# Four-layer block in fp32: cross-attention weights loaded in halves, layer-norm statistics in smaller groups, activation tables asked for ahead

### What is the reference?

```python
x = x + tanh(g_xattn[0]) * L0_xattn(layernorm(x), ctx, ...)  # 16 heads of 16, softmax, biases
x = x + tanh(g_ffn[0])   * L0_ffn(layernorm(x), ...)         # top-1 of 8 experts, inner width 512
x = x + tanh(g_xattn[1]) * L1_xattn(layernorm(x), ctx, ...)  # 16 heads of 16, RMS norm of q and k
x = x + tanh(g_ffn[1])   * L1_ffn(layernorm(x), ...)         # 16 causal heads of 128, then a
                                                             # mixture of 16 experts (top 6) and a shared one
```

### What was edited?

- The weights of a cross-attention lie in two halves, loaded apart with a semaphore each. For the first one, half 0 holds K and Q, half 1 holds V and O. The product V of batch 0 moves behind the scores of batch 0.
- x comes in three parts (batches 0 and 1, 2 and 3, 4 to 7), the first as the first transfer of all. Statistics follow the parts; those of batches 4 to 7 are taken one a step inside the pipeline, each with a reciprocal square root of its own on GpSimd. VectorE, not GpSimd, normalises batches 0 and 1. Constants for the routing move from VectorE's start to GpSimd in step 2.
- Before the second cross-attention the norms come in groups (0, 1), (2, 3), (4 to 7). Batches 0 and 1 are normalised right behind the addition of batch 3. The addition of batch 7 and the statistics of the last group move behind both halves of the softmax of batch 0.
- ScalarE runs a one-column Exp before the second cross-attention's steps, and a one-column Silu before the final mixture's steps.
- `fill` shrinks from 24 to 10 products at the start and from 10 to 4 before the second cross-attention.

```diff
-            load(0)
-            sp.dma_start(WX[0][:, :, :], wx_d[0]).then_inc(wx_in[0], 16)
+            rows(0)
             sp.dma_start(cols[:, :, :].rearrange("p a c -> p (a c)"), col_d).then_inc(col_in, 16)
+            load(0)
+            weights(0, 0)
+            sp.dma_start(gates[:, :], gate_d.partition_broadcast(P)).then_inc(gate_in, 16)
+            rows(1)
+            weights(0, 1)
             sp.dma_start(vecs[:, 0:2, :].rearrange("p a d -> p (a d)"), vec_d[0:2 * D].partition_broadcast(P)).then_inc(vec_in, 16)
-            for b in range(1, CTX):
-                load(b)
+            load(1)
+            load(2)
+            load(3)
+            rows(2)
...
-                fill(24, 0)
+                fill(10, 0)
...
+                    if n == -1:
+                        pe.wait_ge(wx_in[0][1], 16)
+                        rows("V", 0, m_.cT[0])
...
-            fill(10, 7)
+            fill(4, 7)
...
                 key_columns(act, MOST, B)
+
+                nc.scalar.activation(warm[:, 0:1], mhalf[:, 0:1], ACT.Exp)
...
+            nc.scalar.activation(warm[:, 1:2], mhalf[:, 1:2], ACT.Silu)
             for half in range(2):
                 for c in range(C):
                     act.wait_ge(s.t_done, C * half + c + 1)
...
+        X_PARTS = [(0, FIRST), (FIRST, EARLY), (EARLY, B)]
...
                 for n in steps():
                     if has(n + 1):
                         softmax(n + 1, 0)
+                    if n == -1:
+                        values(0)
...
                     if has(n):
                         normalise(n)
+                    if n + EARLY in range(EARLY, B):
+                        rest_of_rows(n + EARLY)
...
                 if has(n + 1):
                     softmax(n + 1, 1)
+                if n == -1:
+                    rest_of_rows()
...
             for n in range(B):
+                if not L and n + 3 in range(EARLY, B):
+                    power(pool, "ln1", n + 3)
+                if not L and n == 2:
+                    routing_constants()
+                if L and n == 1:
+                    power(pool, "ln3", EARLY)
...
                 if b == FIRST:
                     keys_power(MOST, B, 2)
-                if b == FIRST + 2:
+                if b == FIRST + 1:
                     power(pool, "ln3")
+                if b == FIRST + 3:
+                    power(pool, "ln3", FIRST)
...
+            def row_stats(part):
+                b0, b1 = X_PARTS[part]
+                dve.wait_ge(x_in[part], 16)
+                for b in range(b0, b1):
+                    i = v.bn_stats(st[:, b, :], X[:, b, :])
+                ch.link(i)
+                moments(ch, b0, b1)
+
+            def row_stats_of(b):
+                dve.wait_ge(x_in[2], 16)
+                ch.link(v.bn_stats(st[:, b, :], X[:, b, :]))
+                moments(ch, b, b + 1)
+
+            row_stats(0)
...
+            powered(dve, "ln1")
+            for b in range(FIRST):
+                ln_scale(xb0.xn[b][:, :], X[:, b, :], b).then_inc(xs[0].ln_done, 1)
...
+            row_stats(1)
...
-            for b in range(B):
+            for b in range(B - 1):
                 add_experts(dve, ch, b)
                 if b == FIRST - 1:
                     moments(ch, 0, FIRST)
                     normalise_keys(dve, MOST, B, 2)
-                if b >= B - FIRST:
+                if b == EARLY - 1:
+                    moments(ch, FIRST, EARLY)
                     powered(dve, "ln3")
-                    ln_scale(xb1.xn[b - B + FIRST][:, :], X[:, b - B + FIRST, :], b - B + FIRST).then_inc(xs[1].ln_done, 1)
-            moments(ch, FIRST, B)
-            xattn_dve(dve, 1, ch)
+                    for k in range(FIRST):
+                        ln_scale(xb1.xn[k][:, :], X[:, k, :], k).then_inc(xs[1].ln_done, 1)
+
+            def last_rows():
+                add_experts(dve, ch, B - 1)
+                moments(ch, EARLY, B)
+
+            xattn_dve(dve, 1, ch, last_rows)
```

More of the change, by code:

```diff
@@ L80, in build @@
         X = sb("X", [P, B, D])
-        WX = [sb(f"WX{i}", [P, C, 4 * D]) for i in range(2)]
+        WX = [sb(f"WX{i}", [P, 2, C, 2 * D]) for i in range(2)]
         head_rows = sb("head_rows", [P, HT])
@@ L100, in build @@
         mhalf = sb("mhalf", [P, B])
+        warm = sb("warm", [P, B])
         in_ms = sb("in_ms", [P, B])
@@ L234, in build @@
         cw_d = nc.dram_tensor("cw_d", (E1, T), F32).ap()
-        x_in = [sem("x_in0"), sem("x_in1")]
+        x_in = [sem(f"x_in{i}") for i in range(3)]
         gate_in, vec_in, late_in, out_done = sem("gate_in"), sem("vec_in"), sem("late_in"), sem("out_done")
-        wx_in = [sem("wx_in0"), sem("wx_in1")]
+        wx_in = [[sem(f"wx_in{i}{half}") for half in "ab"] for i in range(2)]
         const_done, pairs_done, tg_done, col_in = sem("const_done"), sem("pairs_done"), sem("tg_done"), sem("col_in")
@@ L361, in first_turns @@
         def first_turns(n):
+            first = [("V", 0, "D")] if n == -1 else []
             early = [(name, 2, reader) for name, reader in (("K", "A"), ("V", "D")) if n == -1]
-            late = [] if n == 0 else [("K", n + 2, "A")], [] if n == 0 else [("V", n + 2, "D")]
+            late = [] if n == 0 else [("K", n + 2, "A")], [] if n in (-2, 0) else [("V", n + 2, "D")]
             def routed(*bs):
@@ L369, in first_turns @@
             last, end = n == B - 1, n == B
-            return [*(routed(0, 1) if last else []), ("cxT", n - 1, "A"), *((f"P{i}", n, "A") for i in range(4)),
+            return [*first, *(routed(0, 1) if last else []), ("cxT", n - 1, "A"), *((f"P{i}", n, "A") for i in range(4)),
                     *(routed(4) if end else []), ("O", n - 1, "D"), *late[0], ("oT", n, "A"), ("Q", n + 2, "A"), *late[1],
@@ L416, in xattn_pe, with weights @@
         def xattn_pe(pe, L):
-            s, m_, W = xs[L], xbs[L], WX[L]
+            s, m_ = xs[L], xbs[L]
+            half_of = {"K": (0, 0), "VQ"[1 - L]: (0, D), "VQ"[L]: (1, 0), "O": (1, D)}
+            def weights(name, c, a0, a1):
+                half, w0 = half_of[name]
+                return WX[L][:, half, c, w0 + a0:w0 + a1]
             def read(name, b):
@@ L438, in normed, with columns @@
                 rows_to_columns("xT", b, m_.xn[b % 2])
-            def columns(name, b, w0, src):
+            def columns(name, b, src):
                 out = bank(name, b)
@@ L444, in columns, with rows @@
                     for c in range(C):
-                        m = nc.tensor.matmul(out[:, o * P:(o + 1) * P], W[:, c, w0 + o * P:w0 + (o + 1) * P], src[:, c, :], start=(c == 0), stop=(c == C - 1))
+                        m = nc.tensor.matmul(out[:, o * P:(o + 1) * P], weights(name, c, o * P, (o + 1) * P), src[:, c, :], start=(c == 0), stop=(c == C - 1))
                 m.then_inc(s.turn_done, 1)
-            def rows(name, b, w0, src):
+            def rows(name, b, src):
                 out = bank(name, b)
                 for c in range(C):
-                    m = nc.tensor.matmul(out[:, 0:D], src[:, c, :], W[:, c, w0:w0 + D], start=(c == 0), stop=(c == C - 1))
+                    m = nc.tensor.matmul(out[:, 0:D], src[:, c, :], weights(name, c, 0, D), start=(c == 0), stop=(c == C - 1))
                 m.then_inc(s.turn_done, 1)
@@ L455, in keys @@
                 pe.wait_ge(s.ctx_in[b % CTX], 16 * (b // CTX + 1))
-                columns("K", b, 0, m_.cT[b % CTX])
+                if b == 0:
+                    pe.wait_ge(wx_in[0][0], 16)
+                columns("K", b, m_.cT[b % CTX])
             def queries(b):
                 read("xT", b)
-                columns("Q", b, 2 * D, m_.xT)
+                columns("Q", b, m_.xT)
             def query_squares(b):
@@ L515, in output @@
                 read("cxT", b)
-                rows("O", b, 3 * D, m_.cxT)
+                rows("O", b, m_.cxT)
             def router(b):
@@ L537, in xattn_pe @@
                 pe.wait_ge(Es.zeroed, 1)
-                fill(24, 0)
+                fill(10, 0)
                 pe.wait_ge(psum_zeroed, 1)
-                pe.wait_ge(wx_in[0], 16)
                 for n in steps():
@@ L563, in xattn_pe @@
                         queries(n + 2)
-                    if has(n + 2) and n != 0:
-                        rows("V", n + 2, D, m_.cT[(n + 2) % CTX])
+                    if has(n + 2) and n not in (-2, 0):
+                        rows("V", n + 2, m_.cT[(n + 2) % CTX])
                     if last:
@@ L587, in xattn_pe @@
                         keys(2)
-                        rows("V", 2, D, m_.cT[2])
+                        rows("V", 2, m_.cT[2])
                 return
@@ L761, in build, with group @@
         EARLY, MOST, FIRST = B // 2, B - 2, 2
-        POWERS = [("ln1", 0, EARLY), ("ln1", EARLY, B), ("ln2", 0, EARLY), ("ln2", EARLY, MOST), ("ln2", MOST, MOST + 1), ("ln2", MOST + 1, B), ("ln3", 0, FIRST), ("ln3", FIRST, B),
+        X_PARTS = [(0, FIRST), (FIRST, EARLY), (EARLY, B)]
```

(73 more changed lines are left out.)

### What did one profiled run look like?

The page is one execution under the profiler, slowest core; times in us unless marked ns, Lnnn a source line. Parts: engine busy times, 40 slices in busy tenths (PEclk is TensorE's granted clock), DMA queues, the critical chain, the costliest instruction groups (busy, mean ns, idle before and its releaser), DMA issues.

```text
span 776.4 us, 13496 instructions
## 1 busy us (share of the span) xinstructions
PE 742.0 (96%) x4636; PEld 605.4 (78%) x4637; DVE 421.1 (54%) x806; ACT 342.9 (44%) x813; POOL 248.7 (32%) x298
## 2 busy tenths in 40 slices
PE   8999989999869989999999999999989999999998
PEld 6787746666557767889988998898868888888886
DVE  6878451121467774544454445445564565656565
ACT  3888212222258773544454445444453332233223
POOL 5203240000444673732222321322223443444430
PEclk9999999999989999999999999999999999999999
DMA  8970221111300010101101100010014334333331
GB/s 315 420 278 2 55 81 35 47 41 41 109 15 2 1 35 1 35 22 55 35 20 34 54 20 34 20 62 21 0 41 126 97 119 115 115 114 102 115 101 55
DMA packets 25606, 58.04 MB, mean 75 GB/s; under 512 B 3536, under 2 KB 14416, under 8 KB 24288
## 3 DMA queue, kind: packets, MB, share of 16 engines
q1 hardware_dynamic: 24800, 55.42, 21.9%
q0 software_dynamic: 768, 2.10, 0.8%
HBM read 51.41 MB, written 6.09 MB: 74 GB/s over the span
## 4 chain that ended last, share of the span: by engine, by line
PE 80%; DVE 7%; ACT 6%; POOL 3%; DMA 2%; issue 2%; SPq 0%; DVEq 0%; POOLq 0%; ACTq 0%
PE PS L338 15%; PE PS L340 15%; PE PS L339 15%; PE PS L1636 7%; PE PS L1378 7%; PE PS L1393 3%; PE PS L445 3%; PE PS L478 2%; PE PS L487 2%; PE PS L451 2%; PE PS L1642 2%; PE PS L500 1%; POOL Z L816 1%; DVE x_mx L834 1%; PE PS L433 1%
## 5 line engine op out<-in xcount | busy, mean ns | idle before, releaser
L338 PE MATMUL PS<-tTh,wh 128*128 128x512 f32 x200 | 78.4, 392 | 1.4 <-ACT act_s L1170 0.9
L1181 ACT ACTIVATE hhh<-hh 128x512 fp32r<-128x512 f32 x50 | 31.6, 632 | 105.1 <-DVE hh L1207 94.7
L340 PE MATMUL PS<-tTh,wl 128*128 128x512 f32 x200 | 77.9, 390 | 0.0
L339 PE MATMUL PS<-tTl,wh 128*128 128x512 f32 x200 | 77.9, 389 | 0.0
L637 DVE TENSOR_TENSOR hhl<-hh,hhh 128x512 fp32r<-128x512 f32 x50 | 52.4, 1048 | 34.9 <-ACT hhh L1181 34.9
L1747 ACT ACTIVATE sm<-sm,nmx 128x128 f32<-128x128 f32 x128 | 49.6, 389 | 37.7 <-DVE nmx L1810 37.7
L1273 POOL CAST wh<-wraw 128x512 fp32r<-128x512 f32 (+1 forms) x50 | 26.1, 523 | 110.6 <-PE PS L340 110.6
L637 DVE TENSOR_TENSOR oTl<-PS,oTh 128x512 fp32r<-128x512 f32 x32 | 22.1, 691 | 71.6 <-ACT oTh L1741 71.6
L1275 POOL TENSOR_TENSOR wl<-wraw,wh 128x512 fp32r<-128x512 f32 (+1 forms) x50 | 58.0, 1160 | 8.4 <-POOL wh L1273 7.9
L1850 POOL CAST ah<-araw 128x512 fp32r<-128x512 f32 (+1 forms) x32 | 16.2, 506 | 134.4 <-PE PS L340 134.4
L1378 PE MATMUL PS<-WE,xsT 128*128 x120 | 56.4, 594 | 0.1
(11 more groups left out here) (255 smaller groups left out, 1844.0 us busy)
## 6 DMA issues: line engine op xcount, KB each, us to landing
WE<-moe SPq DMA_DIRECT2D x8, 1536.0 KB, 14.3
wraw<-moe SPq DMA_DIRECT2D x25, 384.0 KB, 3.0
araw<-attn SPq DMA_DIRECT2D x16, 384.0 KB
cwb<-cw_d SPq DMA_DIRECT2D x20, 256.0 KB, 3.9
WX<-wx SPq DMA_DIRECT2D x2, 1024.0 KB, 8.3
avraw<-attn_v SPq DMA_DIRECT2D x8, 256.0 KB
xs_d<-zeros SPq DMA_DIRECT2D x1, 1920.0 KB, 17.7
xs_s<-xs_d SPq DMA_DIRECT2D x15, 128.0 KB, 2.0
```

The costliest lines, as they stand in the source:

```text
L338: nc.tensor.matmul(out, wh_, xh_, start=first, stop=False, **kw)
L339: nc.tensor.matmul(out, wh_, xl_, start=False, stop=False, **kw)
L340: return nc.tensor.matmul(out, wl_, xh_, start=False, stop=last, **kw)
L1181: nc.scalar.activation(hhh[half][:, :], hh[half][:, :], ACT.Copy).then_inc(s.hi_done, 1)
```

### What were the times without the change?

| what | value |
|---|---|
| median of 3 runs | 778.97 us (778.62 to 780.02) |
| profiled execution | 778.13 us, span 776.4 us |
| PE (TensorE matmul) busy | 742.0 us, 96% of the span |
| DVE (VectorE) busy | 421.1 us, 54% |
| ACT (ScalarE) busy | 342.9 us, 44% |
| POOL (GpSimd) busy | 248.7 us, 32% |
| chain that ended last | PE 80%, DVE 7%, ACT 6%, POOL 3%, DMA 2%, issue 2% |

### Faster or slower?

The edit saved 1.2% of the run time.

The changed kernel takes 769.62 us (median of four, 769.51 to 770.23) beside 779.19 us for the kernel before (778.62 to 780.02): a ratio of 0.9877, 95% interval 0.9861 to 0.9892, or 9.6 us faster. In a second, later measurement the ratio was 0.9897 (0.9873 to 0.9920). The profiled execution took 770.23 us with a span of 768.4 us, 8.0 us less than the span before. The traces show less than the medians because the traced execution of before, at 778.13 us, lay under its median and the traced one of after, at 770.23 us, over its own.

What follows compares the result with a forecast made beforehand. TensorE was taken as busy nearly everywhere, so time could come only from its waits: start 3 us, second cross-attention's entry 4.3, final mixture 0.9, sum 8.2 us; predicted 770.8 us, between 767.0 and 774.5.

Steps and rivals of the forecast that it cites:

- The start, forecast 3 us: First cross-attention's start: half the bytes ahead, weights at about 6.5 us, norm ready about then; 4 us off, 1 us back.
- added work: First cross-attention: values of batch 0 between softmax halves and single-row statistics on VectorE give about 1 us back.
- The second entry, forecast 4.3 us: Entry to second cross-attention: projections 3.8 us sooner, no more than 4 counted; Exp load 0.7 off, batch 7 costs 0.5.
- The delay of the later gathers: Second entry: second power on GpSimd delays gathers of batches 6 and 7, one reason to count no more than 4 us.
- the projections might run faster with less idling: Second entry: projections that took 2.08 us behind an idle TensorE may run faster; no size given.
- the rival that the clock did it and not the order: Follow-up's rival, second entry: shorter mostly from work ahead (start, TensorE's clock), not VectorE's order; at most 771 us; no chance given.
- The eighth addition behind the softmax: Second cross-attention's entry: adding batch 7 behind the softmax was counted as costing 0.5 us.
- The tables, forecast 0.7 and 0.9 us: Loads of 1.28 us each: Exp at second entry comes off partly, 0.7; Silu in final mixture's chain, 0.9.
- The strongest way to the other side: Early steps of both attentions: shorter fills leave TensorE at its lower clock, added statistics stretch steps; gain eaten, 780 us.

### Why was the prediction right?

**The main cause.** VectorE works in program order, and before the change the norm of the first two batches of the second cross-attention stood behind the additions of batches that nobody needed yet, the last of them waiting for their gathers. Placing that norm behind the fourth addition, and the eighth addition behind the first softmax, shortened the stretch from the last expert output to the first softmax maximum from 22.27 to 16.82 us in the traces, 5.4 us of 8.0. With this entry alone put back as it was the stretch was 22.36 us again and the kernel took 775.5 us, beside 779.7 us for the kernel before; the change took 769.6 and 771.1 us in its two measurements. The next largest part, 2.0 to 3.2 us, is the start. The two ends of the stretch and the products between, before:

```profile
200.40 0.42 DVE L1550 COPY y_s<-PS 128x256 f32<-128x256 f32 x1 [2.79 <-PE PS L1393]
216.14 0.44 PE L433 MATMUL PS<-ident,x_xn 128*128 128x128 f32 x2 [2.35 <-DVE x_xn L816]
222.67 1.23 DVE L834 TENSOR_REDUCE x_mx<-PS 128x8 f32<-128x1024 f32 x1 [4.58 <-PE PS L478]
```

and after:

```profile
198.17 0.42 DVE L1608 COPY y_s<-PS 128x256 f32<-128x256 f32 x1 [2.79 <-PE PS L1451]
209.00 1.16 PE L335 MATMUL PS<-zeros 128*128 128x512 f32 x4 [0.62 <-ACT K L1493]
210.23 0.44 PE L441 MATMUL PS<-ident,x_xn 128*128 128x128 f32 x2
214.99 1.21 DVE L852 TENSOR_REDUCE x_mx<-PS 128x8 f32<-128x1024 f32 x1
```

The shorter multiplications by zeros belong to this cause and were not run apart from it. The four of the changed kernel end 0.07 us ahead of the transposes of the first norm; ten of them took 2.52 us before and would by estimate have held these transposes for another 1.3 us.

**Size and direction.** Forecast were 8.2 us saved and 770.8 us; measured were 9.6 us and 769.62 us, in the forecast range of 767.0 to 774.5. That the sum came so close is partly luck: the places and the order of their sizes were right, but at the second entry a gain of 1.8 us by the clock had no term, one term had the wrong sign and one was worth nothing that shows, and about 1.3 us went back in stages that the sum left out.

**The start, forecast 3 us.** The estimate was that half the bytes ahead let the weights land at about 6.5 us, together with the norm, for 4 us, less 1 us for added work. The traces show the first product with weights at 7.01 and 8.26 us in two executions of the change, instead of behind transposes that stood until 10.77 before, and the first cross-attention's last maximum 3.2 and 2.0 us earlier. The expected loss is there too: 3.8 us at the first scores are 3.2 us at the end of that stage. The mechanism was tested: with the first product made to wait for both halves it started at 10.17 us, the first scores at 14.64 us (before: 14.19), and the kernel took 775.37 us. The forecast read the late transposes as released by the weights; they hung almost as much on the norm: before, the weights landed at 10.69 us (issued at 2.88, 7.81 us on the way) and GpSimd ended the norm of batch 0 at about 10.46 (9.24 + 1.22), so by estimate earlier weights alone would have given 0.3 us. The halving, the earlier norm and the shorter multiplications by zeros (the 24 ended at 9.37 us) were needed together, and only the halving was tested alone.

**The second entry, forecast 4.3 us, measured 5.4.** The parts of the forecast, 4 us for the earlier norm and 0.7 for the Exp table less 0.5 for the eighth addition, add to 4.2. The forecast took the norm from 215.69 to about 212. Counted from the last expert output it moved from 15.29 to 11.60 us, 3.7 us, as forecast. The delay of the later gathers, which the forecast counted on, is there too: batch 6 is added 15.96 us behind the last expert output instead of 14.43. What was under-sized is what lies behind the norm: 6.98 us from norm to first maximum became 5.22. The forecast said that the projections might run faster with less idling and put no number on it: eight projections and sixteen scores became 1.9 us shorter. The granted clock is the last number but two of these rows (ahead of it stand the stretch, its length and each engine's busy time; behind it the DMA share and GB/s). The kernel before, for its first scores and a later stretch:

```profile
220.50:222.70 2.20, 2.16 (x17) 1.35 (x17) 0.03 (x1) 0.27 (x1) 0.47 (x1) 0.50 0.00 0
227.70:230.00 2.30, 2.25 (x26) 1.95 (x27) 1.08 (x1) 2.19 (x2) 2.25 (x3) 1.00 0.03 7
```

The changed kernel, for its first projections and its first scores:

```profile
211.10:212.40 1.30, 1.26 (x10) 1.14 (x10) 1.05 (x3) 0.06 (x1) 1.06 (x1) 1.00 0.26 76
213.70:214.90 1.20, 1.19 (x17) 0.83 (x18) 0.74 (x2) 0.23 (x1) 1.17 (x1) 1.00 0.38 109
```

Before, TensorE had idled for 2.35 us in front of these products, its clock was 0.50, and eight projections took 2.08 and sixteen scores 2.09 us; after, the clock is 1.00 and they take 1.16 and 1.15. The Trainium skill, "TensorE: Matmul & The Clock Gate", section "What's actually happening", states that TensorE has two clocks, 1.2 GHz after idling and 2.4 GHz when busy; these rows agree, with 0.50 and 1.00.

So the rival that the clock did it and not the order has a share: 3.7 us of the 5.4 are the earlier norm, 1.8 us the faster products. The order goes far to set that share too: with the norm alone put back late, TensorE idled for 5.22 us, projections and scores ran at 0.50, the stretch grew to 24.14 us and the kernel took 777.98 us. The first projections took 2.07 or 2.08 us in all three traces with the late norm and 1.16 us in four of the five with the early one; in the fifth, the kernel that waited for both halves of the weights, they took 1.85 us, so the clock is not settled by the order alone.

**The eighth addition behind the softmax, booked as a cost of 0.5 us.** This term had the wrong sign. With that addition alone put back ahead of the softmax the stretch to the first maximum grew by 1.6 us, and TensorE, waiting 3.31 us for the softmax of batch 0, fell to the lower clock for the next scores and projections (0.50, 2.09 and 2.08 us) and lost another 1.6 us; the kernel took 774.35 us. The first 1.6 us are the queue; the second are read from one trace. The forecast counted the addition of batch 6 ahead of the softmax as a limit, but priced the move of batch 7 only as added work further on. Once the norm is early, VectorE's queue behind the gathers and TensorE's scores are level at the first maximum (214.99 and 214.86 us), so that every further addition ahead of it counts.

**The tables, forecast 0.7 and 0.9 us.** With both early requests taken out the kernel took 770.73 us beside 771.12 with them, so they are worth too little for these runs to show. By the traces the Silu request saves 0.7 us (268.09 against 267.34 and 267.45 us up to the routing weights' transposes), close to the forecast. The Exp request saves nothing that shows: the load of 1.28 us fits a wait of ScalarE, which still waited 1.64 us for TensorE behind the exponentials, and by estimate about 0.7 us of that would be left had the products in front not run at the lower clock in this execution. That a load stands in front of an operation of the path was taken for its being on the path; the row that decides is the next wait behind it. The Trainium skill, "ScalarE activation tables: per-element evaluation and per-set limits", section "What a function is on this engine", gives 1283 ns for a load; the traces agree, with 1.28 us.

**What was not forecast.** Of the 3.2 us from the start 0.8 us went back between the first cross-attention's last maximum and the first scatter, which took 24.67 us in the first trace of the change and 23.90 us before. In the second trace of the change it took 23.91 us. TensorE's timeline at the router's last four products shows the difference, first trace and second trace:

```profile
86.14 1.00 PE L415 MATMUL PS<-rw,rT 128*128 128x8 f32 x4 [0.56 <-ACTq L329]
```

```profile
87.27 0.58 PE L415 MATMUL PS<-rw,rT 128*128 128x8 f32 x4 [0.56 <-ACTq L329]
```

In the first the granted clock around them was 0.50, in the second 1.00, behind the same wait of 0.56 us. The same four products took 0.58 to 0.67 us in all four traces of this study whose stretch was 23.6 to 23.9 us, and 0.99 or 1.00 in all four where it was 24.7. Both happen to one and the same kernel, so this loss differs from execution to execution of the changed kernel; whether the kernel before ever pays it, its one trace cannot show.

**The strongest way to the other side.** It was that shorter multiplications by zeros would leave TensorE at its lower clock at both entries. At the first entry the eight products took 1.11 and 1.13 us in the two traces of the change, as before (1.06). At the second the reverse happened, with 1.00 granted: TensorE now stands 0.07 us in front of the first transposes instead of 2.35. VectorE's added statistics took 0.6 us back in the first attention and did not eat the gain.

### What carries over to other kernels?

Behind a row of gathers, look at which engine's program order stands between the data that is there and the stage that waits for it: put the first tile's norm in front of the additions that later tiles need, and whatever the first tile does not need behind its first long step. Price a wait of TensorE with what follows it, since behind gaps of 2.35, 3.31 and 5.22 us here the next products took about twice as long, and once behind one of 1.54 us. A table load is on the path only if its engine does not wait for something else right behind it.

### What was not expected of the hardware?

One and the same program opened at different times: the first product with weights of the changed kernel started at 7.01 us without a wait in one execution and at 8.26 us in another, where it waited 1.15 us for the 512 KB of the first half. That moved the end of the first cross-attention by 1.1 us and the end of the span by 0.4 us (768.4 and 768.8).

The clock is no more steady. Behind the same wait of 1.54 us at the same place, ahead of the second batch's scores in the second cross-attention, the eight projections that follow took 1.16 us at 1.00 in the change and 2.08 us at 0.50 in the kernel without the early tables. In the kernel that waited for both halves of the weights the first eight projections took 2.05 us behind a wait of 3.31 us, where they took 1.11 us right behind the multiplications by zeros; they took 2.05 us as well in the kernel with the last sum ahead, behind a wait of only 0.79 us and with a granted clock of 1.00 in its row, and 1.13 us behind waits of 1.04, 1.08 and 1.15 us in three others. What decides stays open.
